# An attention and routed-expert block on one core: four edits to the turns that compute and send each group's places

## The chip, the cores and the metric

The kernel runs on one core of one Trainium2 chip. The metric is the device time of one execution in microseconds. The core has five engines with a queue each: TensorE (PE; its weight loads are listed as PEld), VectorE (DVE), ScalarE (ACT), GpSimd (POOL) and SyncE (SP, which issues DMAs). An engine works through its queue in order, and the queues meet in semaphores.

## The reference, cut to what matters

```
h   = layernorm(x) * (1 + ca) + sa                   # x: 8 batches x 1024 tokens x 128
q,k,v = project(layernorm(h))                        # 8 query heads of 64, one key and one value head
q,k = l2norm(q) * 4, l2norm(k) * 4
y   = softmax(q k^T) v @ Wout
x   = x + ga * layernorm(y)
h2  = layernorm(x) * (1 + cb) + sb
e   = argmax(softmax(h2 @ router_w^T))               # one of 8 experts for each of the 8192 tokens
x   = x + gb * (relu(h2 @ fc[e])^2 @ proj[e])
```

The argmax splits the tokens over the experts. The kernel sorts them: each token's row is written to a table in DRAM, in the region of its expert, at the next free place, and the expert products then run over blocks of 128 rows.

## The kernel before, in words

The work comes in 64 *turns* M, one for each tile of 128 tokens, eight for each batch (M = 8b + m), and eight *steps* s in a turn. A step is one attention unit: 512 queries of one head against 256 keys. In step X = 8M + s TensorE multiplies the values of unit X-2 (16 products for each of `probs` and `rest`, L1391 and L1394; all are called PV here), then computes the scores of unit X+2 (L1202); ScalarE takes the exponential (L665); VectorE forms `rest`, the part of a probability that bf16 drops (L1065, "the subtraction" below, one in each step). The order on every engine's queue is written out by hand in one function `macro(b, par, m)` per engine.

Around the attention units every turn carries, spread over its steps, the work of other tiles: normalising and projecting a tile of the next batch (L1208, L1212, L1214 on TensorE; `ss`, `zz`, `qn`, `qs`, `v_hl` on VectorE), and finishing an earlier one (output projection L1318, second layer norm, router logits L1330). GpSimd does the small powers that stand for a reciprocal square root (`rq` at L502, `rs` at L498 and L557), the sum of the two halves of an attention output (`o_sum`, L507) and its scaling (`o_all`, L513), and it issues the indirect DMAs that write rows to the table (`send_rows`, L487, 128 rows of 1552 bytes each). TensorE's step 5 turns `o_all` (L1362), and waits there, among others, for ScalarE's copy of the logits `lg` (L735). That copy stands on ScalarE's queue behind `v_hl` (L648), which needs `rq`, and one exponential.

Four tiles make a *group* for routing. Call the turns with m % 4 = 0, 1, 2, 3 turns **a, b, c, d**; they repeat as a cycle.

- At the end of turn b, VectorE makes the choices of the group: five instructions from `lg_max` to `chosen16` (L1147 to L1159), each waiting for the one before.
- In step 3 of turn c, TensorE counts ranks within the group into `ps_m0`: a product with `below`, three with `ones16` (L1335, L1338), and one that adds the counts of all earlier groups (`counted`, L1341).
- In step 4 of turn c, VectorE turns ranks into destinations (L1095 to L1106): `place` adds the region's base, `c_sum` counts the group, then a wait, `place_c` keeps the chosen expert's place, `counted` takes in `c_sum`, a wait, `dest` sums, a wait, `dest_i` converts. Behind them on the queue stand `t_a`, `yg`, `h_a`, `pay` and the next subtraction.
- GpSimd sends two tiles in turn c and two in turn d. On its queue the order in a turn is: `o_sum` of the unit pair before, `rq`, `o_all`, `rs`, **the two sends**, `o_sum` of this turn's pair, `o_all`, `rs` for the second layer norm.

After the 64 turns come a few more in which the last tiles finish while the first expert blocks begin, then the expert blocks alone.

Of the kernel before, what the change touches and what calls it, by code (L numbers as in the profile page):

```python
# [26 lines left out]
def build(nc, x, norm_g, wq, wkv, wout, out_g, router, fc, proj, c, wmod, out):  # L27
# [20 lines left out]
    CAP = NTOK + P  # L48
# [11 lines left out]
    with ExitStack() as ctx:  # L60
# [76 lines left out]
        place = sb("place", [P, GT, E])  # L137
# [127 lines left out]
        s_jr = sem("ranks_product")  # L265
        s_pl = sem("place_steps")
# [208 lines left out]
        def _(pool):  # L475
# [51 lines left out]

            def macro(b, par, m):
# [13 lines left out]
                if m % 4 in (2, 3) and known(M - 10, 0, NT) and not (after_last(b) and m == 6):  # L542
                    grp = group_of(b, m)
                    k0 = (m - 10) % PR if m % 4 == 2 else (m - 9) % PR
                    q0 = M - 10 if m % 4 == 2 else M - 9
                    for n in range(2):
                        send_rows(q0 + n, k0 + n, b, grp)
# [7 lines left out]
                if known(r1, 0, NT):  # L555
                    wait(pool, s_v2, 3 * (M + 10))
                    g.tensor_tensor(rs_3[:], zz[:, NQK + 1:NQK + 2], power[:, 0:1], ALU.pow).then_inc(s_r3, 1)  # L557
                finish_at(M, 4)
# [7 lines left out]
            def constants_1():  # L566
                for e in range(E):
                    g.memset(first_pref[:, e:e + 1], float(E - e))
                    g.memset(e_base[:, e:e + 1], float(e * CAP))
                for e in range(E):  # L570
                    g.memset(tri[:, e, 0:e + 1], 1.0)
                    if e + 1 < E:
                        g.memset(tri[:, e, e + 1:E], 0.0)
                g.memset(done[:], 0.0)
# [185 lines left out]
        def _(dve):  # L760
# [291 lines left out]
            def macro(b, par, m):  # L1052
# [6 lines left out]
                for s in range(NS):  # L1059
# [31 lines left out]
                    if s == 4:  # L1091
                        if m % 4 == 2 and known(r2, 3, NT + 1):
                            grp = group_of(b, m)
                            wait(dve, s_jr, grp + 1)
                            v.tensor_tensor(place[:], ps_m0[:, 0:GT * E].rearrange("p (t e) -> p t e", e=E),  # L1095
                                            e_base[:].rearrange("p (o e) -> p o e", o=1).broadcast_to([P, GT, E]),
                                            ALU.add)
                            v.tensor_reduce(c_sum[:], chosen16[:].rearrange("p t e -> p e t"), AX_X,
                                            ALU.add).then_inc(s_pl, 1)
                            dve.wait_ge(s_pl, 3 * grp + 1).then_inc(s_dgo, 1)  # L1100
                            v.tensor_tensor(place_c[:], place[:], chosen16[:], ALU.mult)
                            v.tensor_tensor(counted[:], counted[:], c_sum[:], ALU.add).then_inc(s_pl, 1)
                            dve.wait_ge(s_pl, 3 * grp + 2).then_inc(s_dgo, 1)
                            v.tensor_reduce(dest[:], place_c[:], AX_X, ALU.add).then_inc(s_pl, 1)
                            dve.wait_ge(s_pl, 3 * grp + 3).then_inc(s_dgo, 1)
                            v.tensor_copy(dest_i[:, m // 4, :], dest[:]).then_inc(s_dest, 1)  # L1106
# [29 lines left out]
                    if s == 7:  # L1136
# [7 lines left out]
                        if m % 4 == 1 and known(r2, 3, NT):  # L1144
# [16 lines left out]
                                            ALU.is_equal).then_inc(s_ch, 1)  # L1161
                    if final(b) and 3 <= m < 6:
                        early_map(NS * (m - 3) + s - 4)
# [9 lines left out]
        def _(pe):  # L1173
# [124 lines left out]
            def macro(b, par, m):  # L1298
                M = b * TB + m
                ta, t, r, r1, r2 = M + 9, M + 8, M - 4, M - 5, M - 6  # L1300
                for s in range(NS):
# [29 lines left out]
                    if s == 3 and m % 4 == 2 and known(r2, 3, NT + 1):  # L1331
# [5 lines left out]
                        for n in range(1, GT):  # L1337
# [4 lines left out]
                                  counted[:].rearrange("p (o e) -> p o e", o=1).broadcast_to([P, GT, E]),  # L1342
                                  start=False, stop=True, skip_group_check=True).then_inc(s_jr, 1)
# [92 lines left out]
```

## Time and profile before

| | |
|---|---|
| runs | 1320.17 us median of 3 (1319.38 to 1320.31) |
| profiled execution | 1318.95 us, of which the span from first to last instruction is 1317.2 us |
| TensorE busy in the span | 1268.1 us (96%) |
| VectorE | 1150.7 us (87%) |
| ScalarE | 917.8 us (70%) |
| GpSimd | 767.2 us (58%) |

Busy time excludes waits for semaphores. A TensorE that stands "busy" may still be held up, since the ends of its products are modelled; so the rows below also give the distances from one turn to the next. A window from one query projection (L1212) to the next is one turn of TensorE; the turns of VectorE are cut at the subtraction of step 0.

### The profile page before, as it was taken

To read this page: it belongs to the slowest core of one execution; us is meant where nothing else is said; L and a number is where in the kernel's file an instruction comes from. 1 tells how busy PE (TensorE), PEld (TensorE's weight loads), DVE (VectorE), ACT (ScalarE), POOL (GpSimd) and SP (SyncE) were. 2 spreads that over 40 slices of the span, in tenths; PEclk is the share of its full clock that TensorE was granted. 3 is DMA by queue.
4 is the path that set the end of the run, shared out by engine and by line. 5 is a ranking of instruction groups with operands and counts; after the bars stand their busy time and mean duration, and the time that the engine had idled before them with its cause. 6 is when DMAs were issued, how large, how long until landed. Compare 5 with 4: busy or idle time off the path is not lost.

```text
span 1317.2 us, 38118 instructions
## 1 busy us (share of the span) xinstructions
PE 1268.1 (96%) x13420; PEld 978.2 (74%) x13420; DVE 1150.7 (87%) x2656; ACT 917.8 (70%) x1572; POOL 767.2 (58%) x663
## 2 busy tenths in 40 slices
PE   5699999999999999999999999999999999899997
PEld 2377777777777777777777777777777777788996
DVE  6799999999999999999999999999999888665443
ACT  4577777777777777777777777777777666556664
POOL 4555565757565665656665747574657453555444
PEclk8599999999999999999999999999999999999999
DMA  2422211212121122212111212121212011145542
GB/s 67 93 67 58 65 50 43 56 30 50 38 53 42 46 52 50 46 45 50 44 45 32 52 44 58 34 58 39 58 32 54 16 34 46 40 129 153 166 127 64
DMA packets 137754, 76.55 MB, mean 58 GB/s; under 512 B 93625, under 2 KB 131150, under 8 KB 137568
## 3 DMA queue, kind: packets, MB, share of 16 engines
q1 hardware_dynamic: 130944, 56.99, 19.1%
q0 software_dynamic: 6624, 17.12, 3.8%
q8 instruction: 112, 1.84, 0.6%
q14 instruction: 74, 0.61, 0.2%
HBM read 34.37 MB, written 19.18 MB: 41 GB/s over the span
## 4 chain that ended last, share of the span: by engine, by line
PE 79%; DVE 11%; issue 6%; POOL 1%; ACT 1%; DMA 0%; DVEq 0%; POOLq 0%; SPq 0%; ACTq 0%
PE ps_s L1202 27%; PE ps_o L1391 15%; PE ps_o L1394 14%; PE ps_s L1286 5%; DVE rest L1065 4%; PE ps_m L1318 4%; PE ps_m L1212 3%; PE ps_s L1274 3%; PE ps_s L1276 2%; PE ps_m L1362 2%; DVE qn L813 1%; PE ps_m L1214 1%; DVE ss L804 1%; DVE st L766 1%; DVE qs L831 1%
## 5 line engine op out<-in xcount | busy, mean ns | idle before, releaser
L665 ACT ACTIVATE probs<-ps_s 128x1024 f32<-128x1024 f32 x512 | 524.0, 1024 | 189.8 <-PE ps_s L1202 189.5
L1065 DVE TENSOR_TENSOR rest<-probs 128x1024 bf16<-128x1024 f32 x512 | 634.4, 1242 | 5.4 <-ACT probs L665 4.3
L1202 PE MATMUL ps_s<-q_T,k_T 128*128 128x512 f16 x2048 | 528.2, 381 | 5.7 <-issue 5.7
L1391 PE MATMUL ps_o<-v_hl,probs 128*128 128x129 bf16 x4096 | 520.6, 220 | 1.7 <-DVE rest L1065 0.7
L1394 PE MATMUL ps_o<-v_hl,rest 128*128 128x129 bf16 x4096 | 520.3, 220 | 0.0
L1391 PEld LDWEIGHTS ps_o<-v_hl,probs 128*128 128x128 bf16 x4096 | 401.4, 99 | 47.5 <-ACT o_raw L718 23.9
L1394 PEld LDWEIGHTS ps_o<-v_hl,rest 128*128 128x128 bf16 x4096 | 400.9, 98 | 13.8 <-issue 0.3
L507 POOL TENSOR_TENSOR o_sum<-o_raw 128x256 f32<-128x256 f32 x128 | 152.6, 1192 | 285.6 <-ACT o_raw L718 285.0
L1202 PEld LDWEIGHTS ps_s<-q_T,k_T 128*128 128x128 f16 x2048 | 180.0, 98 | 128.8 <-issue 8.8
L502 POOL TENSOR_TENSOR rq<-zz,power 128x10 f32<-128x10 f32 x64 | 163.1, 2549 | 33.7 <-DVE zz L806 33.3
L513 POOL TENSOR_TENSOR o_all<-o_sum,o_rin 128x256 f32<-128x256 f32 x128 | 101.8, 795 | 68.2 <-DVE o_rin L1073 36.5
L487 POOL DMA_INDIRECT routed_rows<-pay,dest_i x64 | 98.7, 1543 | 55.7 <-issue 55.4
L718 ACT COPY o_raw<-ps_o 128x516 f32<-128x516 f32 x128 | 75.2, 588 | 59.4 <-PE ps_o L1394 59.3
L487 POOL DMA_INDIRECT out_dram<-qkv,tok_i x71 | 70.0, 986 | 70.6 <-DVE qkv L1047 65.1
L498 POOL TENSOR_TENSOR rs<-ve,power 128x2 f32<-128x2 f32 (+1 forms) x78 | 85.1, 1091 | 16.1 <-DVE ve L774 15.8
L557 POOL TENSOR_TENSOR rs<-zz,power 128x1 f32<-128x1 f32 x64 | 77.6, 1213 | 12.9 <-DVE zz L774 11.4
L1286 PE MATMUL ps_s<-pj_T,probs 128*128 x568 | 79.7, 284 | 0.2
L1274 PE MATMUL ps_s<-hT,fc_sb 128*128 128x128 bf16 x568 | 75.0, 223 | 2.0 <-DVE hT_lo L1034 1.4
L1212 PE MATMUL ps_m<-wq_sb,hT_a 128*128 128x512 f32 x128 | 72.8, 652 | 3.9 <-ACT hT_a L624 3.9
L1276 PE MATMUL ps_s<-hT_lo,fc_sb 128*128 128x128 bf16 x568 | 74.5, 217 | 0.0
L1318 PEld LDWEIGHTS ps_m<-wout_sb,oT 128*128 128x128 f32 x512 | 66.8, 192 | 8.5
L813 DVE TENSOR_TENSOR qn<-qkv,rq 128x576 f32<-128x576 f32 x64 | 71.1, 1110 | 2.3 <-POOL rq L502 2.2
(180 smaller groups left out, 1556.7 us busy)
## 6 DMA issues: line engine op xcount, KB each, us to landing
q_T<-routed_rows SPq DMA_DIRECT2D x71, 194.0 KB, 2.5
x_in<-in_L_attn_x_dram SPq DMA_DIRECT2D x64, 64.0 KB, 2.3
x_res<-in_L_attn_x_dram SPq DMA_DIRECT2D x64, 64.0 KB
pay<-mod_rows SPq DMA_DIRECT2D x64, 64.0 KB, 3.2
pj_in<-n_L_ffn_expert_proj_dram SPq DMA_DIRECT2D x8, 256.0 KB, 3.9
fc_sb<-in_L_ffn_expert_fc_dram SPq DMA_DIRECT2D x8, 256.0 KB, 4.0
routed_rows<-filler SPq DMA_DIRECT2D x8, 194.0 KB, 3.4
rows_f<-mod_rows SPq DMA_DIRECT2D x8, 192.0 KB, 3.5
```

The costliest lines, as they stand in the source:

```text
L487: return g.indirect_dma_start(dst, bass.IndirectOffsetOnAxis(ap=idx, axis=0), src, None, **bounds)
L502: g.tensor_tensor(rq[:], zz[:, 0:NQK + 1], power[:, 0:NQK + 1], ALU.pow).then_inc(s_rq, 1)
L507: g.tensor_tensor(o_sum[:], o_raw[:, um, :, 0:DH], o_raw[:, um, :, DH:2 * DH], ALU.add).then_inc(s_osum, 1)
L665: a.activation(probs[:, k % RING, :], ps_s[:, k % 2, :, :].rearrange("p k n -> p (k n)"), ACT.Exp).then_inc(s_exp, 1)
L1065: v.tensor_tensor(rest[:, s % RING, :], pr, top(pr), ALU.subtract).then_inc(s_rest, 1)
L1202: last = te.matmul(ps_s[:, s2 % 2, jc, :], k_T[:, kp, part, ch * P:(ch + 1) * P], q_T[:, kp, half, h, :], start=(part == 0), stop=(part == 1))
L1212: te.matmul(ps_m0[:, 0:INNER], hT_a[:], wq_sb[:], start=True, stop=True).then_inc(s_jq, 1)
L1274: te.matmul(ps_s[:, 0, j % 2, c4 * P:(c4 + 1) * P], wc, top(hT[:, j % 2, :]), start=(n == 0), stop=False)
L1286: last = te.matmul(ps_s[:, 1, j % 2, 0:D], act2[:, j % 2, c4 * P:(c4 + 1) * P], wd[:, c4 * D:(c4 + 1) * D], start=(c4 == 0), stop=(c4 == H ...
L1318: last = te.matmul(ps_m0[:, 0:D], oT[:, j, :], wout_sb[:, j, :], start=(j == 0), stop=(j == INNER // P - 1))
L1391: te.matmul(o, top(probs[:, s1 % RING, :])[:, cols_], vv, start=(jj == 0 and jc == 0 and it % 2 == 0), stop=False, skip_group_check=True)
L1394: last = te.matmul(o, rest[:, s1 % RING, cols_], vv, start=False, stop=(jj == 3 and jc == 1), skip_group_check=True)
```

## The change

Four edits, and one size that goes with them:

1. TensorE adds the region's base: a further product `ones16` x `base16` in step 3 of turn c (128 times e * CAP / 128). CAP, the size of a region, is rounded up from 8320 to 9216 rows so that e * CAP / 128 is exact in bf16. VectorE's `place` goes; `place_c` reads the product from PSUM.
2. `c_sum` moves from step 4 of turn c to the end of turn b, behind `chosen16`, with its own semaphore.
3. VectorE's chain of places keeps two of its three waits.
4. GpSimd's two sends of turns c and d move from the middle of the turn's queue to its end, behind the `rs` of the second layer norm (not after the last batch, where they stay).

```
-    CAP = NTOK + P
+    CAP = 8 * P * ((NTOK + P + 8 * P - 1) // (8 * P))
...
+            def send_two(b, m, M):
+                grp = group_of(b, m)
+                k0 = (m - 10) % PR if m % 4 == 2 else (m - 9) % PR
+                q0 = M - 10 if m % 4 == 2 else M - 9
+                for n in range(2):
+                    send_rows(q0 + n, k0 + n, b, grp)
...
                 finish_at(M, 2)
-                if m % 4 in (2, 3) and known(M - 10, 0, NT) and not (after_last(b) and m == 6):
-                    ...
+                if after_last(b) and m in (2, 3):
+                    send_two(b, m, M)
...
                     g.tensor_tensor(rs_3[:], zz[:, NQK + 1:NQK + 2], power[:, 0:1], ALU.pow).then_inc(s_r3, 1)
+                if m % 4 in (2, 3) and known(M - 10, 0, NT) and not after_last(b):
+                    send_two(b, m, M)
...
+                    g.memset(base16[:, e:e + 1], float(e * CAP // P))
...
                             wait(dve, s_jr, grp + 1)
-                            v.tensor_tensor(place[:], ps_m0[:, 0:GT * E]..., e_base[:]..., ALU.add)
-                            v.tensor_reduce(c_sum[:], chosen16[:]..., AX_X, ALU.add).then_inc(s_pl, 1)
-                            dve.wait_ge(s_pl, 3 * grp + 1).then_inc(s_dgo, 1)
-                            v.tensor_tensor(place_c[:], place[:], chosen16[:], ALU.mult)
-                            v.tensor_tensor(counted[:], counted[:], c_sum[:], ALU.add).then_inc(s_pl, 1)
-                            dve.wait_ge(s_pl, 3 * grp + 2).then_inc(s_dgo, 1)
+                            v.tensor_tensor(place_c[:], ps_m0[:, 0:GT * E]..., chosen16[:], ALU.mult).then_inc(s_pl, 1)
+                            wait(dve, s_cs, grp + 1)
+                            v.tensor_tensor(counted[:], counted[:], c_sum[:], ALU.add)
+                            dve.wait_ge(s_pl, 2 * grp + 1).then_inc(s_dgo, 1)
                             v.tensor_reduce(dest[:], place_c[:], AX_X, ALU.add).then_inc(s_pl, 1)
...
                                             ALU.is_equal).then_inc(s_ch, 1)
+                            wait(dve, s_ch, grp + 1)
+                            v.tensor_reduce(c_sum[:], chosen16[:]..., AX_X, ALU.add).then_inc(s_cs, 1)
...
                         te.matmul(ps_m0[:, 0:GT * E], ones16[:], counted[:]...,
+                                  start=False, stop=False, skip_group_check=True)
+                        te.matmul(ps_m0[:, 0:GT * E], ones16[:], base16[:]...,
                                   start=False, stop=True, skip_group_check=True).then_inc(s_jr, 1)
```

## Rows read from the trace of the kernel before

**Rows 1.** Windows of eleven cycles, M = 8 to 51, their sum: window, PE, PEld, DVE, ACT, POOL.
```profile
sum 756.58, PE 751.72 PEld 569.61 DVE 727.38 ACT 557.28 POOL 471.92; mean PE 68.34 PEld 51.78 DVE 66.13 ACT 50.66 POOL 42.90
```

**Rows 2.** Windows of single TensorE turns b, c, d of one cycle, M = 33 to 35.
```profile
621.44:638.38 16.94, 16.94 (x182) 12.96 (x180) 16.00 (x34) 12.70 (x21) 8.76 (x8) 1.00 0.18 45
638.38:655.59 17.21, 17.21 (x186) 13.00 (x185) 16.37 (x41) 12.68 (x21) 10.01 (x8) 1.00 0.19 44
655.59:673.17 17.58, 17.22 (x181) 12.87 (x180) 17.07 (x37) 12.56 (x21) 15.15 (x11) 1.00 0.28 73
```

**Rows 3.** Timeline of TensorE, turns c and d: start, us, line, tile, [idle before].
```profile
646.01 0.18 PE L1341 MATMUL ps_m<-counted,ones 128*128 128x32 bf16 x1
646.04 0.22 PE L1391 MATMUL ps_o<-v_hl,probs 128*128 128x129 bf16 x1
...
653.81 0.23 PE L1391 MATMUL ps_o<-v_hl,probs 128*128 128x129 bf16 x1
...
667.20 0.63 PE L1362 MATMUL ps_m<-ident,o_all 128*128 128x128 f32 x4 [0.36 <-issue]
```

**Rows 4.** Timeline of VectorE, turns a, c and d of that cycle.
```profile
617.16 1.21 DVE L1065 TENSOR_TENSOR rest<-probs 128x1024 bf16<-128x1024 f32 x1
618.29 0.75 DVE L820 SCALAR_TENSOR_TENSOR v_hl<-qkv,rq,v_hl 128x64 bf16<-128x64 f32 x1
...
623.36 1.22 DVE L1065 TENSOR_TENSOR rest<-probs 128x1024 bf16<-128x1024 f32 x1
...
650.24 0.18 DVE L1095 TENSOR_TENSOR place<-ps_m,e_base 128x32 f32<-128x32 f32 x1
...
651.10 0.18 DVE L1104 TENSOR_REDUCE dest<-place_c 128x4 f32<-128x32 f32 x1
...
651.54 0.35 DVE L791 SCALAR_TENSOR_TENSOR t_a<-x_in,mv,rows_x 128x128 f32<-128x128 f32 x1
...
652.54 1.22 DVE L1065 TENSOR_TENSOR rest<-probs 128x1024 bf16<-128x1024 f32 x1
...
654.67 1.21 DVE L1065 TENSOR_TENSOR rest<-probs 128x1024 bf16<-128x1024 f32 x1
...
659.19 1.21 DVE L1065 TENSOR_TENSOR rest<-probs 128x1024 bf16<-128x1024 f32 x1
...
662.70 1.22 DVE L1065 TENSOR_TENSOR rest<-probs 128x1024 bf16<-128x1024 f32 x1
```

**Rows 5.** Timeline of ScalarE in turn d.
```profile
665.78 0.35 ACT L648 ACTIVATE v_hl<-qkv,rq 128x64 bf16<-128x64 f32 x1 [1.57 <-POOL rq L502]
...
666.94 0.15 ACT L735 COPY lg<-ps_m 128x8 f32<-128x8 f32 x1
```

**Rows 6.** Timeline of GpSimd over the cycle.
```profile
617.79 1.17 POOL L507 TENSOR_TENSOR o_sum<-o_raw 128x256 f32<-128x256 f32 x1 [2.12 <-ACT o_raw L718]
...
622.12 1.47 POOL L557 TENSOR_TENSOR rs<-zz,power 128x1 f32<-128x1 f32 x1 [0.30 <-DVE zz L774]
626.96 1.74 POOL L507 TENSOR_TENSOR o_sum<-o_raw 128x256 f32<-128x256 f32 x1 [3.36 <-ACT o_raw L718]
628.65 1.96 POOL L502 TENSOR_TENSOR rq<-zz,power 128x10 f32<-128x10 f32 x1
...
654.99 1.73 POOL L487 DMA_INDIRECT routed_rows<-pay,dest_i  x1 [0.30 <-issue]
...
662.87 2.88 POOL L502 TENSOR_TENSOR rq<-zz,power 128x10 f32<-128x10 f32 x1 [0.42 <-DVE zz L806]
```

**Rows 7.** Groups of instructions by line: busy us, mean ns, idle before.
```profile
L1098 DVE TENSOR_REDUCE c_sum<-chosen 128x8 f32<-128x32 bf16 x16 | 3.1, 195 | 0.0
L1101 DVE TENSOR_TENSOR place_c<-place,chosen 128x32 f32<-128x32 f32 x16 | 3.1, 193 | 2.3
```

**Rows 8.** Timeline of GpSimd in the setup, the instruction behind the constants.
```profile
11.62 0.55 POOL L498 TENSOR_TENSOR rs<-ve,power 128x1 f32<-128x1 f32 x1 [0.79 <-DVE ve L774]
```

**Rows 9.** All sends, line L487: ns min/median/max, first and last start.
```profile
L487 POOL DMA_INDIRECT routed_rows<-pay,dest_i x64: 956/1710/2096, 240.2 to 1204.8; - x64
```

More of the change, by code:

```diff
@@ L136, in build @@
         c_sum = sb("c_sum", [P, E])
-        place = sb("place", [P, GT, E])
+        base16 = sb("base16", [P, E], BF16)
         place_c = sb("place_c", [P, GT, E])
@@ L265, in build @@
         s_jr = sem("ranks_product")
+        s_cs = sem("group_counted")
         s_pl = sem("place_steps")
@@ L541, in macro @@
                 finish_at(M, 2)
-                if m % 4 in (2, 3) and known(M - 10, 0, NT) and not (after_last(b) and m == 6):
[L543 to L547, printed above, removed]
+                if after_last(b) and m in (2, 3):
+                    send_two(b, m, M)
                 if after_last(b) and m == 6:
@@ L1094, in macro @@
                             wait(dve, s_jr, grp + 1)
[L1095 to L1099, printed above, removed]
-                            dve.wait_ge(s_pl, 3 * grp + 1).then_inc(s_dgo, 1)
-                            v.tensor_tensor(place_c[:], place[:], chosen16[:], ALU.mult)
-                            v.tensor_tensor(counted[:], counted[:], c_sum[:], ALU.add).then_inc(s_pl, 1)
-                            dve.wait_ge(s_pl, 3 * grp + 2).then_inc(s_dgo, 1)
+                            v.tensor_tensor(place_c[:], ps_m0[:, 0:GT * E].rearrange("p (t e) -> p t e", e=E),
+                                            chosen16[:], ALU.mult).then_inc(s_pl, 1)
+                            wait(dve, s_cs, grp + 1)
+                            v.tensor_tensor(counted[:], counted[:], c_sum[:], ALU.add)
+                            dve.wait_ge(s_pl, 2 * grp + 1).then_inc(s_dgo, 1)
                             v.tensor_reduce(dest[:], place_c[:], AX_X, ALU.add).then_inc(s_pl, 1)
-                            dve.wait_ge(s_pl, 3 * grp + 3).then_inc(s_dgo, 1)
+                            dve.wait_ge(s_pl, 2 * grp + 2).then_inc(s_dgo, 1)
                             v.tensor_copy(dest_i[:, m // 4, :], dest[:]).then_inc(s_dest, 1)
@@ L1161, in macro @@
                                             ALU.is_equal).then_inc(s_ch, 1)
+                            wait(dve, s_ch, grp + 1)
+                            v.tensor_reduce(c_sum[:], chosen16[:].rearrange("p t e -> p e t"), AX_X,
+                                            ALU.add).then_inc(s_cs, 1)
                     if final(b) and 3 <= m < 6:
@@ L1342, in macro @@
                                   counted[:].rearrange("p (o e) -> p o e", o=1).broadcast_to([P, GT, E]),
+                                  start=False, stop=False, skip_group_check=True)
+                        te.matmul(ps_m0[:, 0:GT * E], ones16[:],
+                                  base16[:].rearrange("p (o e) -> p o e", o=1).broadcast_to([P, GT, E]),
                                   start=False, stop=True, skip_group_check=True).then_inc(s_jr, 1)
```

## The prediction

> **What bounds the kernel now.** The page's first part comes first: it shows TensorE busy for nearly the whole span and VectorE not far behind, so either could set the pace, and a share of the whole cannot say which. Next, windows of whole cycles of four turns: eleven of them take 756.58 us [rows 1], 68.78 each. Then windows of single TensorE turns: turn b takes 16.94 (turn a the same), turn c 17.21, turn d 17.58 [rows 2]. In turn b TensorE is busy for the whole window, so I take 16.94 as its own work. The rank products of turn c follow each other and the next PV by 0.03 (646.01 to 646.04, [rows 3]), five of them some 0.14. Four turns of pure TensorE work are then 4 x 16.94 + 0.14 = 67.90, and 0.88 of a cycle is waiting. Twelve cycles lie between the first group (turn 10) and the last turn with projections (turn 55): 12 x 0.88 = 10.6 us is the most that the change can win there. The last batch has no `rq`, and the expert blocks keep their order.
>
> Now where the 0.88 arises. In turn c the PV at 653.81 [rows 3] starts as the subtraction of step 5 ends (652.54 + 1.22 = 653.76, [rows 4]): VectorE is late, and TensorE loses 17.21 - 16.94 - 0.14 = 0.13. In turn d it loses 17.58 - 16.94 = 0.64 in front of the `o_all` products at 667.20. Their wait goes back over ScalarE: `lg` ends at 667.09, one exponential behind `v_hl`, which had stood 1.57 waiting for `rq` [rows 5]; `rq` ends at 662.87 + 2.88 = 665.75 [rows 6]. So from the end of `rq` to TensorE's products is 1.45, and **the end of `rq` in turn d sets the end of the cycle**. This `rq` ends 6.56 behind VectorE's first subtraction of the turn (659.19, [rows 4]). It takes 2.88 where the one at 628.65 takes 1.96: it was issued just behind the subtraction of 662.70 and does not get on until that one ends. The cycle hangs on two numbers: when VectorE begins turn d (659.19), and how long after that `rq` ends (6.56).
>
> **The change part by part.**
>
> *The chain of places (edits 1 to 3).* From `place` to `t_a` it takes 651.54 - 650.24 = 1.30 [rows 4]. Afterwards it starts with `place_c`, 0.19 long, and a wait that costs 2.3 / 16 = 0.14 [rows 7]; `counted` fits beside that wait; from `dest` to `t_a` remains 651.54 - 651.10 = 0.44. Sum 0.77, 0.53 saved. No row has `place_c` on PSUM; `place` read PSUM in 0.18, so it costs between nothing and some hundredths more; I take nothing. `c_sum` is added to turn b: 0.195 and some 0.03 for its wait, 0.22; behind it waits the first subtraction of turn c. Its own count is ready long before step 4. VectorE gains 0.53 - 0.22 = 0.31 by `t_a`.
>
> *The base product* costs TensorE 0.03 a group, 0.4 us in twelve; below nothing it cannot go, and no more than its 0.18 of row 646.01 (2.2 us). I take 0.03, and it vanishes wherever TensorE waits for `rq` anyway. The eight constants extend GpSimd's setup, which ends 0.79 before the next instruction is wanted [rows 8]; I take zero, and at worst some tenths once, if that gap were too short. A larger CAP moves the same bytes: zero.
>
> *The sends leave the middle of turns c and d.* Two costs go and one comes. Today they keep `o_sum` back, which then collides with VectorE's last steps: from the step-5 subtraction of turn c to the first of turn d is 659.19 - 652.54 = 6.65. In turn a, without sends, the same stretch is 623.36 - 617.16 = 6.20, one collision included: `o_sum`, issued at 617.79, runs against `v_hl`, 0.75 for half the row of a 0.35 `t_a` [rows 4, 6]. In turn c `o_sum` would come a little before that stretch, since ScalarE runs further ahead there, and meet `t_a` to `pay`. I charge it once: bounds zero and 0.74 (the longest it could hold VectorE, by `v_hl`); I take the 6.20 with it. VectorE then begins turn d at 652.54 - 0.31 + 6.20 = 658.43, 0.76 earlier.
>
> What comes: the sends now stand between `rs` and the `o_sum` and `rq` of the *next* turn. In the pattern of turn a, `rs` ends at 622.12 + 1.47 = 623.59, 0.23 after the next turn's first subtraction (623.36). A send is issued 0.30 behind what precedes it (the idle time of the row at 654.99). How long does a send take? 0.96 at least, 1.71 at the median, 2.10 at most [rows 9]. The one at 654.99 was issued 0.32 behind a subtraction (654.67) and ended at 656.72, 0.84 after that one's end: it gets going when the subtraction lets go. Let D be the first subtraction of a turn. First send: issued D + 0.5, held until the subtraction ends at D + 1.22, done by D + 2.1. Second: issued D + 2.4, inside the subtraction of step 1 (D + 1.46 to 2.67), done at D + 3.5. The subtraction of step 2 starts at D + 3.51 (662.70 - 659.19), and `o_sum` comes in the same moment. Turn b shows what follows: `o_sum` issued at 626.96, just behind the subtraction of 623.36 + 3.51 = 626.87, takes 1.74, and `rq` ends at 628.65 + 1.96 = 630.61, which is D + 7.25. So `rq` slips from D + 6.56 to D + 7.25.
>
> *Sum.* In turn d `rq` ends at 658.43 + 7.25 = 665.68 instead of 665.75: 0.07 a cycle, 0.8 us in twelve. Turn a, behind the sends of turn d, ends in the D + 7.25 of turn b, which TensorE survives without a wait. SP's queue is passed by nothing. The four DMAs of a cycle land later by half a turn, and their rows' buffers are used again three turns on. In the tail the sends keep their place; VectorE gains 0.3 twice, off the path: 0. Against the profiled execution: 1318.95 - 0.8 = 1318.1. That execution lies 1.2 below the median of the runs, so for the median 1320.17 - 0.8 = 1319.4.
>
> A rule of the Trainium skill speaks for a better outcome. Its page "SBUF — State Buffer", section "Who interferes with whom", holds that a tensor_tensor with both inputs in SBUF takes only the read side of the ports shared with GpSimd, and infers that descriptor generation, which writes, is not stalled by it. By that rule every send would take 0.96 here and be done by D + 2.7, ahead of the subtraction, which is the first rival below. The trace disagrees: the median send takes 1.71 beside these subtractions.
>
> **The rivals.**
>
> *First: the sends are over in time.* If both run at 0.96 they end at 0.5 + 0.96 + 0.3 + 0.96, D + 2.7; `o_sum` slips in before the step-2 subtraction and `rq` stays at D + 6.56. Turn d then no longer waits: `rq` comes 0.76 earlier against a wait of 0.64. If `o_sum` still pushes back the step-5 subtraction of turn c, TensorE keeps 0.3 to 0.4 of waiting there and 0.88 shrinks by some 0.45: 12 x 0.45 = 5.4, 1315 us. If that collision is missing as well, nearly all goes: 1311. The same results if `o_sum` costs VectorE nothing in turn c, even with slow sends (`rq` 0.5 earlier: 6 us). For it: the minimum of 0.96. Against: the 654.99 send, issued in the very position the second send will have.
>
> *Second, on the slower side: GpSimd misses its slot.* If the sends take 2.10 each, they end at 0.5 + 2.1 + 0.3 + 2.1 = D + 5.0, after the step-2 subtraction (D + 4.73). The point that decides is `o_sum` being done before the subtraction of step 3 at D + 5.7. Just before it, `rq` ends near D + 7.6: 0.35 - 0.07 = 0.3 a cycle, 1323. Behind it, `rq` waits out another subtraction and ends near D + 8.8: 1.5 in turn d and some 1.2 in turn a, 12 x 2.7 = 32, 1352. For it: `rs` and two sends fill the end of a turn whose VectorE is never idle. Against: the first send starts with nearly a whole subtraction to wait, then has 0.2 before the next.
>
> *Third: the edits don't shorten anything*, because `place_c` waits for TensorE instead. The ranks are done at 646.19, four microseconds before 650.24; 2%, 1320.
>
> **How the numbers follow.** My forecast has 52%: the two shifts cancel. It is a difference of 0.76 and 0.69, each good to some 0.2, so its own range is 1316.5 to 1322. A measurement tells 0.2%, 2.6 us, from no change; of the 52% I put 37 within that, 8 faster, 7 slower. The first rival has 32%, all faster. The second has 14%, 9 for its mild and 5 for its heavy form, all slower. The third 2%. Faster 40%, the same 39%, slower 21%. The range runs from 1311, the near full gain, to 1325, past the mild form of the second rival; some 8% lie below and as many above.
>
> **What would show it.** VectorE's chain from `place_c` to `t_a` at 0.75 to 0.8; turn c beginning 0.2 later relative to TensorE; its stretch from step 5 to turn d near 6.2; sends ending 3.5 after the first subtraction of turns d and a; `rq` there ending at D + 7.25; turn d of TensorE still near 17.5 with `o_all` waiting for `lg`. I am wrong if turn d falls to 17.0, if sends take 0.96 beside subtractions, or if `rq` ends past D + 7.6.

## The result and the profile after

The changed kernel takes 1324.78 us (median of nine runs, 1323.04 to 1325.91), the kernel before in the same session 1320.31: a ratio of 1.0030, 95% interval 1.0021 to 1.0040. It is slower by 4.5 us; the forecast was 0.8 us faster. The kernel before has two levels of its own: of its 77 executions whose clock is on record 55 took 1318.98 to 1321.67 us, at a mean granted clock of 0.983 to 0.985, and 22 took 1322.04 to 1323.67, 21 of them at 0.980 to 0.982 or 0.992 to 0.993.

I cut the profiled execution at the first PV product of turn 8, at that of turn 56 (twelve cycles later) and at the end of the last PV: setup, cycles, last batch, tail. Windows of the kernel before (window, its length, busy time of PE, PEld, DVE, ACT, POOL with instructions, granted clock, DMA share, GB/s):

```profile
197.58:1021.66 824.08, 818.85 (x8697) 620.51 (x8695) 792.26 (x1708) 606.50 (x1004) 512.70 (x385) 1.00 0.20 46
...
1144.59:1317.22 172.63, 157.27 (x1852) 146.63 (x1852) 83.05 (x379) 103.77 (x235) 84.90 (x91) 0.98 0.43 122
```

The same two of the kernel after:

```profile
199.31:1025.16 825.85, 821.20 (x8710) 619.25 (x8707) 800.28 (x1697) 603.10 (x1004) 498.85 (x384) 1.00 0.20 46
...
1148.13:1323.91 175.78, 160.31 (x1854) 149.85 (x1854) 83.31 (x377) 103.81 (x235) 85.60 (x92) 0.97 0.41 122
```

Of the 6.7 us between these two executions 1.7 lie in the setup, 1.8 in the cycles, 3.2 in the tail. The setup varies between executions of one kernel (in a second profile of the changed kernel, a0 below, it is 0.9 longer than before, and in b3, which differs from it in its last four sends alone, 0.2), so the cycles and the tail are what has to be explained: +1.8 where -0.8 was forecast, and +2.4 to +3.2 where nothing was. The row of VectorE is the one to look at: its busy time in the cycles grew by 8.0 us, although the change took work off it.

Turns b, c and d of TensorE, and the sum of the eleven cycles, in the views of [rows 2] and [rows 1], but cut at the first PV of each turn (5.6 us behind the query projection, where those are cut):

```profile
629.19:646.13 16.94, 16.94 (x182) 12.96 (x180) 16.39 (x38) 12.68 (x21) 8.94 (x8) 1.00 0.18 42
646.13:663.76 17.63, 17.39 (x189) 12.94 (x187) 17.02 (x39) 12.56 (x21) 10.80 (x9) 1.00 0.16 37
663.76:681.23 17.47, 17.30 (x183) 12.87 (x181) 16.91 (x34) 12.56 (x21) 12.63 (x10) 1.00 0.22 60
```

```profile
sum 758.25, PE 753.94 PEld 568.40 DVE 734.66 ACT 554.20 POOL 458.37; mean PE 68.54 PEld 51.67 DVE 66.79 ACT 50.38 POOL 41.67
```

Turn d won 0.11 (17.58 to 17.47; its median over the eleven cycles went from 17.59 to 17.30), turn c lost 0.42 (17.21 to 17.63; the median from 17.28 to 17.64). VectorE in turns b, c, d and the a that follows, beside [rows 4]:

```profile
629.21 0.62 DVE L814 SCALAR_TENSOR_TENSOR zz<-clamp,zz,ss 128x9 f32<-128x9 f32 x1
...
643.61 0.21 DVE L1167 TENSOR_REDUCE c_sum<-chosen 128x8 f32<-128x32 bf16 x1
...
652.80 0.18 DVE L1103 TENSOR_TENSOR place_c<-ps_m,chosen 128x32 f32<-128x32 f32 x1
...
653.13 0.19 DVE L1108 TENSOR_REDUCE dest<-place_c 128x4 f32<-128x32 f32 x1
...
653.57 0.35 DVE L799 SCALAR_TENSOR_TENSOR t_a<-x_in,mv,rows_x 128x128 f32<-128x128 f32 x1
...
654.10 0.86 DVE L806 SCALAR_TENSOR_TENSOR h_a<-t_a,rs,rows_x 128x128 f32<-128x128 f32 x1
...
655.08 1.21 DVE L1073 TENSOR_TENSOR rest<-probs 128x1024 bf16<-128x1024 f32 x1
...
660.80 1.22 DVE L1073 TENSOR_TENSOR rest<-probs 128x1024 bf16<-128x1024 f32 x1
...
664.18 0.29 DVE L814 SCALAR_TENSOR_TENSOR zz<-clamp,zz,ss 128x9 f32<-128x9 f32 x1
664.40 1.78 DVE L1073 TENSOR_TENSOR rest<-probs 128x1024 bf16<-128x1024 f32 x1
...
681.25 0.94 DVE L814 SCALAR_TENSOR_TENSOR zz<-clamp,zz,ss 128x9 f32<-128x9 f32 x1
```

Four of these instructions are longer than their kind, each beside an `o_sum` of GpSimd: `zz` at 629.21 (0.62 instead of 0.23), `h_a` at 654.10 (0.86 instead of 0.34), the step-2 subtraction at 664.40 (1.78 instead of 1.22) and `zz` at 681.25 (0.94). The step-2 subtraction is as long in every turn d of the twelve cycles (1.78 to 1.81). GpSimd in the same stretch, beside [rows 6], shows that `o_sum` itself took no harm; it ran in 0.73 to 0.74:

```profile
629.08 0.73 POOL L508 TENSOR_TENSOR o_sum<-o_raw 128x256 f32<-128x256 f32 x1 [3.01 <-ACT o_raw L726]
...
654.08 0.73 POOL L508 TENSOR_TENSOR o_sum<-o_raw 128x256 f32<-128x256 f32 x1 [1.78 <-ACT o_raw L726]
...
661.22 1.73 POOL L488 DMA_INDIRECT routed_rows<-pay,dest_i  x1 [0.18 <-issue]
663.26 1.06 POOL L488 DMA_INDIRECT routed_rows<-pay,dest_i  x1 [0.30 <-issue]
664.34 0.74 POOL L508 TENSOR_TENSOR o_sum<-o_raw 128x256 f32<-128x256 f32 x1
665.03 2.99 POOL L503 TENSOR_TENSOR rq<-zz,power 128x10 f32<-128x10 f32 x1
...
681.41 0.74 POOL L508 TENSOR_TENSOR o_sum<-o_raw 128x256 f32<-128x256 f32 x1
```

In [rows 5] `v_hl` waited 1.57 for `rq`; it still waits 1.31, and in turn c TensorE stands 0.24 for the step-5 subtraction, where the prediction had found a loss of 0.13. ScalarE, then TensorE:

```profile
668.06 0.35 ACT L656 ACTIVATE v_hl<-qkv,rq 128x64 bf16<-128x64 f32 x1 [1.31 <-POOL rq L503]
```

```profile
656.35 0.23 PE L1401 MATMUL ps_o<-v_hl,probs 128*128 128x129 bf16 x1 [0.24 <-DVE rest L1073]
```

The lines of [rows 7] and the sends of [rows 9] after the change (min/median/max in ns); `place_c`, which now reads PSUM, takes 0.18 instead of 0.19, and the median send takes 1.06 instead of 1.71:

```profile
L1167 DVE TENSOR_REDUCE c_sum<-chosen x16: 207/208/211, 230.5 to 1201.1; 128x8 f32<-128x32 bf16 x16
```

```profile
L1103 DVE TENSOR_TENSOR place_c<-ps_m,chosen x16: 175/177/183, 239.7 to 1204.5; 128x32 f32<-128x32 f32 x16
```

```profile
L488 POOL DMA_INDIRECT routed_rows<-pay,dest_i x64: 958/1058/2186, 248.1 to 1210.5; - x64
```

### The profile page after: what moved, and what is told of

Read it like the earlier page. It is cut to its first block, busy times and chain, and to the rows that moved or that the text cites. A ratio compares the mean times of both kernels' runs of the same rounds, so it can differ in the third digit from the quotient of the medians.

```text
span 1323.9 us, 38126 instructions
## 1 busy us (share of the span) xinstructions
PE 1274.7 (96%) x13436; PEld 980.3 (74%) x13436; DVE 1157.7 (87%) x2640; ACT 914.5 (69%) x1572; POOL 754.3 (57%) x671
## 4 chain that ended last, share of the span: by engine, by line
PE 67%; DVE 18%; issue 10%; ACT 2%; POOL 2%; DMA 0%; DVEq 0%; POOLq 0%; SPq 0%; ACTq 0%
PE ps_s L1209 22%; PE ps_o L1401 12%; PE ps_o L1404 12%; DVE rest L1073 7%; PE ps_s L1293 5%; PE ps_m L1325 3%; PE ps_m L1219 3%; PE ps_s L1281 3%; PE ps_s L1283 2%; DVE qn L821 2%; PE ps_m L1372 1%; ACT probs L673 1%; DVE ss L812 1%; DVE st L774 1%; DVE qs L839 1%
## 5 line engine op out<-in xcount | busy, mean ns | idle before, releaser
L508 POOL TENSOR_TENSOR o_sum<-o_raw 128x256 f32<-128x256 f32 x128 | 136.3, 1065 | 265.5 <-ACT o_raw L726 264.9
L503 POOL TENSOR_TENSOR rq<-zz,power 128x10 f32<-128x10 f32 x64 | 173.9, 2717 | 33.7 <-DVE zz L814 31.0
L514 POOL TENSOR_TENSOR o_all<-o_sum,o_rin 128x256 f32<-128x256 f32 x128 | 91.5, 715 | 137.3 <-DVE o_rin L1081 107.5
L562 POOL TENSOR_TENSOR rs<-zz,power 128x1 f32<-128x1 f32 x64 | 90.5, 1414 | 18.3 <-DVE zz L782 17.8
L488 POOL DMA_INDIRECT routed_rows<-pay,dest_i x64 | 87.3, 1365 | 16.1 <-issue 15.8
```

The costliest lines, as they stand in the source:

```text
L488: return g.indirect_dma_start(dst, bass.IndirectOffsetOnAxis(ap=idx, axis=0), src, None, **bounds)
L503: g.tensor_tensor(rq[:], zz[:, 0:NQK + 1], power[:, 0:NQK + 1], ALU.pow).then_inc(s_rq, 1)
L508: g.tensor_tensor(o_sum[:], o_raw[:, um, :, 0:DH], o_raw[:, um, :, DH:2 * DH], ALU.add).then_inc(s_osum, 1)
```

## The experiments

Twelve kernels were run. This table has each one's median, its ratio to the kernel before timed beside it, and from its profile the setup, the twelve cycles (VectorE's busy time in them behind the stroke) and the tail. The last batch is 122.9 to 123.0 in all but c3 and c4 (124.7).

```
                        us      ratio   95% interval     setup   cycles / VectorE    tail
before (profiled)                                        197.58  824.08 / 792.26    172.63
after                  1324.78  1.0030  1.0021 1.0040    199.31  825.85 / 800.28    175.78
a0 after, again        1324.42  1.0027  1.0017 1.0036    198.46  825.98 / 800.41    175.02
a1 places only         1318.81  0.9986  0.9977 0.9995    198.37  820.32 / 791.48    174.06
a2 sends only          1326.70  1.0044  1.0029 1.0059    198.53  829.33 / 801.68    174.59
a3 region only         1320.15  1.0002  0.9993 1.0012    198.30  823.98 / 792.15    172.84
b1 sends a turn later  1315.32  0.9958  0.9944 0.9971    198.21  818.12 / 778.89    174.15
b2 rq first            1329.03  1.0062  1.0047 1.0076    198.88  830.28 / 797.58    174.91
b3 last sends mid-turn 1323.85  1.0026  1.0016 1.0035    197.75  825.85 / 800.29    175.54
b5 one send a turn     1317.01  0.9968  0.9955 0.9981    199.43  818.36 / 785.36    174.47
b6 o_sum behind zz     1321.49  1.0003  0.9994 1.0012    198.36  823.05 / 786.65    174.93
c1 quarter o_sum       1315.84  0.9965  0.9952 0.9978    198.73  818.22 / 786.62    173.84
c3 before, 1.7 added   1323.17  1.0016  1.0008 1.0025    198.83  824.01 / 792.19    173.84
c4 after, 1.7 added    1325.75  1.0039  1.0024 1.0054    198.17  825.89 / 800.33    174.12
```

**Which edit costs: a0 to a3.** a0 is the changed kernel once more. a1 has edits 1 to 3, with the sends in the middle of their turns as before; a2 has the moved sends alone; a3 the larger region alone:

```diff
 a1, against the changed kernel
-                if after_last(b) and m in (2, 3):
+                if m % 4 in (2, 3) and known(M - 10, 0, NT) and not (after_last(b) and m == 6):
                     send_two(b, m, M)
...
-                if m % 4 in (2, 3) and known(M - 10, 0, NT) and not after_last(b):
-                    send_two(b, m, M)
 a3, against the kernel before
-    CAP = NTOK + P
+    CAP = 8 * P * ((NTOK + P + 8 * P - 1) // (8 * P))
```

> The changed kernel once more, unaltered, to see what of its 4.5 us lies where. In its profile the twelve cycles were only 1.8 us longer than before, the stretch ahead of turn 8 was 1.7 and the stretch behind the last attention unit 3.1 longer. Theory A (VectorE pays for o_sum in turns d and a; what lies outside the cycles is one execution's accident, TensorE's granted clock in the setup and at the start of the tail): the cycles are again near 68.84 us each, and the two outer stretches fall back to within 1 us of before in this profile; the timed runs then leave some 2.5 us unexplained. Theory C (the larger region or the setup costs time in every execution): the outer stretches are again 1.5 and 3 us longer. Time by either: 1324.8.

> Edits 1 to 3 (base on TensorE, c_sum in turn b, one wait fewer) with the sends left in the middle of turns c and d. Theory A (the moved sends are the whole loss): VectorE begins turn d 0.31 us earlier and rq still ends 6.56 after that, so a cycle shrinks by 0.3 to 68.4, 12 x 0.3 = 3.7 us: 1316.6. Theory B (the longer end of turn b is the loss, since VectorE has no slack there): turn c of TensorE grows to about 17.6 as in the changed kernel, a cycle grows by 0.2 to 0.4: 1323 to 1325. Theory C (region, setup): 1316.6 + 2.7 = 1319.3.

> Edit 4 alone: the sends close turns c and d, the chain of places and the region stay as before. Theory A: all of the loss and the 0.31 a cycle that edits 1 to 3 give back: 68.67 + 0.17 + 0.31 = 69.15 a cycle, some 6 us over before, 1326. In the trace o_sum of turns d and a starts 3.5 after the first subtraction and stretches the subtraction of step 2 or zz by 0.5 to 0.7. Theory B: no loss from the sends: 1318 to 1320. Theory C: 1324.

> The kernel before with regions of 9216 instead of 8320 rows and nothing else. Theories A and B: same instructions, same bytes, 1320.3. Theory C: the part of the loss that is not in the cycles comes with it, 1323.

a1's cycles are 3.8 us shorter than before's, twelve times the 0.31 that the prediction worked out for VectorE's chain; a2's are 5.2 us longer; a3's are the same. The sum of a1 and a2, +1.5, is near the +1.8 of the whole change. So the loss in the cycles is the sends' alone, and the edits of the places do what they were worked out to do. Outside the cycles neither theory held. a0's setup and tail are 0.9 and 2.4 longer than before's, where Theory A had both within 1 and Theory C had 1.5 and 3; the region of Theory C costs nothing (a3). And a1's time, 1318.81, is 2.2 over the 1316.6 of Theory A: its tail is 1.4 longer than before's.

**Who is stretched: b2 and c1.** b2 takes `rq` ahead of the `o_sum` that stands behind the sends in turns d and a; c1 leaves the order and makes that `o_sum` a quarter as long, by leaving out three of its four groups of columns.

```diff
 b2
+                rq_first = m % 4 in (3, 0) and not after_last(b) and known(M - 1, 0, NT)
+                if rq_first and known(t, 0, NT):
+                    rsqrt_qk(t)
                 if known(M - 1, 0, NT):
...
-                if known(t, 0, NT):
+                if known(t, 0, NT) and not rq_first:
 c1, in sum_o
+                nt = 1 if um == 1 and ((u + 1) // 2) % 4 in (3, 0) else HT
-                g.tensor_tensor(o_sum[:], o_raw[:, um, :, 0:DH], o_raw[:, um, :, DH:2 * DH], ALU.add)...
+                g.tensor_tensor(o_sum[:, 0:nt], o_raw[:, um, 0:nt, 0:DH], o_raw[:, um, 0:nt, DH:2 * DH], ALU.add)...
```

> The changed kernel with one exchange on GpSimd in turns d and a: rq goes ahead of the o_sum that follows the sends. In the changed kernel that o_sum starts at the same moment as the step-2 subtraction of turn d (1.78 instead of 1.22 us long) and beside the zz of turn a (0.94 instead of 0.23). Theory A (VectorE, which has no idle time left in any turn, pays for the GpSimd instruction that is laid beside it): without the tie turns c and d together give back 0.5 to 1.2 us, twelve cycles 6 to 14 us: 1310 to 1318 us. Rival B (rq is only held by a later subtraction, as before, and o_sum stretches another VectorE instruction two steps on; what is won in one place is lost in the next): 1322 to 1326 us, with the twelve cycles at 824 to 827. A third way: norm_o, now behind rq, comes too late for ScalarE's o_raw and TensorE's product: over 1326.

> The changed kernel; the o_sum of o_raw buffer 1 in turns d and a adds only one of its four groups of columns (its output is wrong there), so that the instruction that meets the step-2 subtraction of turn d and the zz of turn a is a quarter as long, in the same place with the same waits. Theory A (VectorE pays for that o_sum and has nothing to spare): step 2 of turn d falls from 2.76 to about 2.2 to 2.4 us, step 1 of turn a from 2.77 to about 2.1 to 2.4, and the twelve cycles shrink by 5 to 10 us: 815 to 821 us, the time 1314 to 1320. Rival (the stretched instructions are beside the path, or the loss of the cycles is in turn c's own o_sum): cycles at 824 to 826, the time 1323 to 1325.

b2 missed what Theory A gave for it; its time is that of the third way, over 1326, but what comes too late is `rs`, for VectorE. The tie is gone, the step-2 subtractions are back at 1.22, but everything behind `rq` on GpSimd comes later, and `o_all` and `rs` now run beside the subtraction of step 4 (1.63). VectorE and GpSimd of turn d:

```profile
671.41 1.63 DVE L1076 TENSOR_TENSOR rest<-probs 128x1024 bf16<-128x1024 f32 x1
...
673.64 0.35 DVE L1123 SCALAR_TENSOR_TENSOR yg<-y_o,rs,rows_f 128x128 f32<-128x128 f32 x1 [0.33 <-POOL rs L499]
```

```profile
669.75 1.12 POOL L508 TENSOR_TENSOR o_sum<-o_raw 128x256 f32<-128x256 f32 x1
...
671.92 1.68 POOL L499 TENSOR_TENSOR rs<-ve,power 128x2 f32<-128x2 f32 x1
```

`rs`, which `yg` and `h_a` need, ends at 673.60; VectorE stands 0.33 for it. Step 4 of turn d takes 3.51 instead of 2.13 (medians). c1 went as Theory A has it: 7.6 us out of the cycles, 8 to 9 out of the time. But the shorter `o_sum` did more than be short. It arrives as late as the full one did (3.53 behind the first subtraction) and this time it is held; in turn d:

```profile
660.04 1.22 DVE L1075 TENSOR_TENSOR rest<-probs 128x1024 bf16<-128x1024 f32 x1
660.05 1.39 POOL L509 TENSOR_TENSOR o_sum<-o_raw 128x64 f32<-128x64 f32 x1
```

So c1 shows that VectorE pays for this `o_sum` and that the cycles hang on it; it doesn't tell length from order of arrival.

**Order of arrival alone: b6.** The changed kernel with one wait more, nothing shortened:

```diff
 b6
                     mm = (m - 1) % TB
+                    if m % 4 in (3, 0) and known(t, 0, NT):
+                        wait(pool, s_z, t + 1)
                     sum_o(2 * M - 1, 1)
```

> The changed kernel whole, with one wait more: in turns d and a GpSimd's o_sum behind the sends also waits for the zz of that turn, which VectorE ends 0.1 us later than the sends end. Nothing is shortened or left out; only the order of arrival at the step-2 subtraction (3.52 us behind VectorE's first) is turned round: o_sum after it instead of 0.05 us before it. Theory A (who comes first decides who is stretched; the sends as such cost VectorE nothing): o_sum is held to the end of the subtraction and takes 1.5 to 1.7 us, zz is back at 0.23 and the subtraction at 1.22 in both turns, rq still ends 7.25 us behind the first subtraction, and the twelve cycles take 818 to 819 us: 1315.5 to 1317. Rival (VectorE pays for each o_sum somewhere, and o_sum, 0.7 us later, pushes rq, rs and o_all into the next steps): 822 to 827 us for the cycles, 1320 to 1325.

In turn d (M = 35, first subtraction at 658.40), VectorE and then GpSimd:

```profile
661.78 0.23 DVE L816 SCALAR_TENSOR_TENSOR zz<-clamp,zz,ss 128x9 f32<-128x9 f32 x1
661.93 1.22 DVE L1075 TENSOR_TENSOR rest<-probs 128x1024 bf16<-128x1024 f32 x1
...
665.73 1.17 DVE L823 TENSOR_TENSOR qn<-qkv,rq 128x576 f32<-128x576 f32 x1 [0.21 <-POOL rq L503]
```

```profile
662.10 1.64 POOL L508 TENSOR_TENSOR o_sum<-o_raw 128x256 f32<-128x256 f32 x1 [0.18 <-DVE zz L816]
663.70 1.99 POOL L503 TENSOR_TENSOR rq<-zz,power 128x10 f32<-128x10 f32 x1
```

`o_sum`, coming 0.17 behind the subtraction instead of 0.06 ahead of it, is held to its end (1.64 instead of 0.74), and `zz` and the subtraction have their own lengths again: 0.23 and 1.22. VectorE's busy time falls by 13.6 us, as in c1. So who comes first decides who is stretched: that part of Theory A is shown. The size that I gave for it was wrong: 823.05, not 818 to 819, and both the cycles and the time lie in the rival's ranges. What the rival says of `rq` holds: it now ends 7.29 behind the first subtraction (663.70 + 1.99 - 658.40), 0.4 later than in c1, and holds `qn` for 0.21; TensorE's turn d stays at 17.29. That is where the prediction had the end of `rq`, and the cycles are 1.0 shorter than before's where it said 0.8. In part that is luck: turn d takes 17.29 where the prediction had it still near 17.5, and turn c 17.45 where it took 17.21 before and the prediction added nothing.

**A better place: b1 and b5.** Edits 1 to 3, and the sends one turn later, in the middle of turns d and a (b1), or one in the middle of each turn (b5):

```diff
 b1
+                if m % 4 in (3, 0) and known(M - 11, 0, NT) and not (after_last(b) and m > 0):
+                    send_late(b, m, M)
 b5
+                if known(M - 11, 0, NT) and not (after_last(b) and m > 1):
+                    send_next(m, M)
...
 both
-                if m % 4 in (2, 3) and known(M - 10, 0, NT) and not after_last(b):
-                    send_two(b, m, M)
```

> The chain of places, count and region base as changed, and the sends neither at the end of turns c and d nor in their middle, but in the middle of the next turn each (d and a), where nothing waits for the places any more. Theory A (what a send costs is what it is laid beside; turn c loses the wait of GpSimd for the places, and turn d gets two sends for two): cycles under the 820.3 us of the kernel with the places alone, the time 1312 to 1318 us. Rival (two sends in one turn fill GpSimd's slot there whichever turn it is, and turn a, which had no sends, now has them): the time of the kernel with the places alone, 1317 to 1320 us, or above it by what turn a loses, up to 1324.

> As the one before, with one send in the middle of each of the four turns instead of two in d and two in a. Theory A: a single send of 1 to 1.7 us fits beside one VectorE subtraction, no turn has GpSimd work over its length, and the cycle comes near four times TensorE's undisturbed 16.9 us or VectorE's mean turn: 1308 to 1316 us. Rival (VectorE paces all turns now, and every turn then has one stretched subtraction more): 1318 to 1326 us.

Both beat both kernels: b1 by 0.42% (0.29 to 0.56) against the kernel before, b5 by 0.32% (0.19 to 0.45), which puts b5's time between its Theory A and its rival. Nothing waits for the places there, and nothing stands between a turn's end and the next `o_sum`: in turn d of b1 it comes 2.84 behind the first subtraction, starting ahead of `zz` and the step-2 subtraction, `rq` ends at 6.56, and TensorE's turn d is 16.94. Turn c stays at 17.45, for there `o_sum` still runs into step 4 and `pay` takes 0.82 instead of 0.28. VectorE and then GpSimd of b1:

```profile
649.70 0.82 DVE L1136 TENSOR_TENSOR pay<-yg,x_res 128x128 f32<-128x128 f32 x1
...
656.17 1.22 DVE L1082 TENSOR_TENSOR rest<-probs 128x1024 bf16<-128x1024 f32 x1
```

```profile
659.01 0.73 POOL L508 TENSOR_TENSOR o_sum<-o_raw 128x256 f32<-128x256 f32 x1 [2.61 <-ACT o_raw L735]
659.85 2.88 POOL L503 TENSOR_TENSOR rq<-zz,power 128x10 f32<-128x10 f32 x1
```

**The tail: b3, c4, c3.** Behind the last PV the changed kernel was granted the lower clock. First eight microseconds of the tail, before and after:

```profile
1144.59:1152.59 8.00, 4.64 (x55) 3.69 (x55) 2.73 (x13) 4.86 (x13) 1.95 (x4) 1.00 0.01 2
```

```profile
1148.13:1156.13 8.00, 5.23 (x43) 4.58 (x44) 2.84 (x13) 3.71 (x11) 2.79 (x5) 0.76 0.14 51
```

At 1.00 the level is 2.4 GHz; a stretch of 1.2 GHz within the window brings the mean to 0.76. It fell in a pause of 1.23 us ahead of the router products, the third of the tail's pauses (0.68, 0.86, 1.23; before 0.68, 0.76, 1.26). b3 puts the sends of turns 62 and 63 back into mid-turn, which brings the 0.86 back to 0.76. c4 and c3 compute eight score products twice in the last batch, in the kernel after and before:

```diff
 b3
-                if after_last(b) and m in (2, 3):
+                if after_last(b) and m in (2, 3) or final(b) and m in (6, 7):
                     send_two(b, m, M)
...
-                if m % 4 in (2, 3) and known(M - 10, 0, NT) and not after_last(b):
+                if m % 4 in (2, 3) and known(M - 10, 0, NT) and not after_last(b) and not (final(b) and m in (6, 7)):
 c3, c4, in scores
-                for jc in range(2):
+                again = 2 if b == NB - 1 and m == 4 and s in (2, 5) else 1
+                for jc in [0, 1] * again:
```

> The changed kernel with only the four sends of the last two turns (M = 62 and 63) put back into the middle of their turns. The tail behind the last PV product took 172.6 to 172.8 us in the two kernels without moved sends and 174.6 to 175.8 in the three executions with moved sends, where the granted clock is 0.5 to 0.7 in the ten microseconds behind its first expert products. Theory T (the sends at the end of turn 63 delay the first VectorE step of the tail by 0.1 us, and TensorE, that much longer idle, gets the lower clock): the tail is back at 172.6 to 173.4 us with a clock of 1.00 there, and the time is 1.5 to 2.5 us shorter than the changed kernel's: 1322 to 1323. Rival (the lower clock comes from what the twelve cycles did before, or by chance): the tail stays at 174.5 to 176 us and the time at 1324 to 1325.

> The changed kernel with eight score products computed twice in one turn of the last batch (1.7 us of TensorE; the output stays the same). In the tail's first pauses the granted clock falls to 0.50 for 7 us in every profiled execution of kernels whose cycles are longer than before's, with pauses that are as long as before's. Theory P (whether the clock falls depends on the moment at which the pauses come, so a shift of 1.7 us is enough to change it): no fall in the tail, which is back at 172.6 to 173.6 us; the time is 0.5 us less to 0.3 us more than the changed kernel's although 1.7 us of work were added: 1323.9 to 1324.8. Rival (the fall comes from what the moved sends or the new work leave behind): the clock falls as before and the 1.7 us come on top: 1326.0 to 1326.5.

> The same eight products in the kernel before, nothing else changed. Theory P: shifted by 1.7 us, the pauses of the tail now meet the lower clock, as in the changed kernel: the tail takes 174.6 to 175.5 us and the time grows by more than was added, by 3.5 to 4 us: 1323 to 1324.5. Rival: the 1.7 us alone, 1321.3 to 1322.3, with a tail of 172.6 to 172.9.

The same window of b3, c4 and c3:

```profile
1146.57:1154.57 8.00, 5.30 (x43) 4.59 (x44) 2.77 (x13) 3.72 (x11) 1.99 (x4) 0.77 0.01 2
```

```profile
1148.77:1156.77 8.00, 4.57 (x52) 3.53 (x53) 2.80 (x13) 4.82 (x13) 2.75 (x5) 1.00 0.13 50
```

```profile
1147.49:1155.49 8.00, 5.31 (x43) 4.59 (x44) 2.73 (x13) 3.71 (x11) 1.94 (x4) 0.79 0.01 2
```

Theory T falls: b3 has before's pauses to the hundredth and the lower clock all the same. In c4, with the longer pause (0.86), the clock stays up; in c3, with the shorter (0.77), it falls. So neither the pause's length nor the moved sends explain it: with a shift of 1.7 us the fall is gone in one kernel and there in the other, as Theory P has it for the clock, in one profiled execution of each. Among the other kernels a1, a3 and b5 have no fall in this window (1.00), and b1 and c1, whose cycles are shorter than before's, have one (0.82 both).

The times agree only in part. c4's median is 1.0 to 1.3 us above the changed kernel's two medians for 1.7 us of added work (expected -0.5 to +0.3, the rival 1.7), but its six executions differ: three at a mean granted clock of 0.985 take 1323.94 to 1325.01, near the 1323.9 to 1324.8 of Theory P, and three at 0.984, 0.981 and 0.993 take 1326.50 to 1328.34, as the rival has it or more. c3 is 2.7 above the kernel before (expected 3.5 to 4, the rival 1.7): its fall was the shorter one, for the eight microseconds that follow are at 1.00 again, in the changed kernel at 0.82.

What the fall costs can be read at GpSimd's first output row: it is issued 11.04 behind the last PV before, 13.02 in the changed kernel and 13.06 in a0, but 11.11 in a1 and 11.21 in c4, which have no fall. That is 2.0 us. The further 1 us, which makes c4's tail 1.5 and a1's 1.4 longer than before's, comes in one step among the expert blocks: between the outputs of blocks 24 and 27 in a1, 18 and 21 in c4. In a0, the changed kernel once more, no such step is found, so it belongs to an execution and not to the change. Nor is the fall the change's alone. Compared at the same mean clock, 0.980 to 0.982, the 15 such executions of the changed kernel (median 1324.56, of 20) are 1.7 above the 17 of the kernel before (1322.91, of 77), near the 1.8 that the cycles lose. None of these 17 was profiled, so that their clock fell in the tail isn't shown; and what in the moment decides, and why the changed kernel meets it so much oftener, stays open.

## Why the prediction was wrong, step by step

The forecast missed by 5.3 us, -0.8 against +4.5. In the profiled executions 2.6 of that lie in the cycles, where a tie was priced by one of its two outcomes, and 2.4 to 3.2 in the tail, which was put at nothing. The measured time lies inside the stated range, at its slower end, but by luck: that end belonged to GpSimd missing its slot, which did not happen.

*What bounds the kernel.* The waits of TensorE were read rightly, but "VectorE not far behind" was left without a price. In the cycle M = 32 to 35 the stretched instructions of VectorE in the kernel after make 0.71 + 0.39 (`zz` in a, b), 3 x 0.48 (`v_hl` in a, b, d), 0.52 (`h_a`), 0.62 (`zz` and the subtraction of d): 3.7 us, where the same reckoning over the cycle's steps gives 2.7 before (0.56 for the subtraction of a, 2 x 0.48 for `v_hl`, 0.57 and 0.35 for `zz` and `t_f` in c, 0.25 for `zz` in d). And VectorE has hardly any time to spare. Its waits over the cycle (what for: us, times, longest), before and after:

```profile
DVE st L766 <- ACT y_o L727: 0.4, 1, 0.4
```

```profile
DVE ve L782 <- DVE mv L778: 0.2, 1, 0.2
```

Before, it waited 0.4 for ScalarE's `y_o` in turn b; after, only for itself. How much of a stretched instruction goes into the cycle depends on what else binds there: b6 and c1 take the same 13.6 us out of VectorE's busy time, but 2.8 and 7.6 out of the cycles, since in b6 `rq` still holds turn d.

*The chain of places* was right: 653.57 - 652.80 = 0.77, `c_sum` 0.21, and the 3.8 us of a1 are its 0.31 twelve times. The base product takes 0.03 (648.14 to 648.17 in TensorE's timeline). The region costs nothing (a3), and the constants show nothing: the setup is 198.37 with them in a1 and 198.30 without them in a3.

*The stretch from step 5 to turn d* was right in its end, not in its make-up: 660.80 - 655.08 = 5.72, and 0.52 for `h_a` just ahead of it, 6.24 against the 6.20 charged. But as the collision falls ahead of the step-5 subtraction, the PV that waits for it is held too, so TensorE's turn c grows; the sum had nothing for that. Only the first rival named this wait, as what would be left there. In b6, without the ties of turns d and a, turn c still takes 17.45 instead of 17.21.

*The sends* end where the prediction put them: first one held to the end of the subtraction (1.73), second one 1.06, done at 664.32, 3.52 behind the first subtraction of the turn (660.80). It said D + 3.5. The inference in the Trainium skill ("SBUF — State Buffer", "Who interferes with whom") that a tensor_tensor does not stall descriptor generation is contradicted here once more: 1.73 beside a subtraction, 0.96 at the least.

*The step that failed is the tie.* "The subtraction of step 2 starts at D + 3.51, and `o_sum` comes in the same moment. Turn b shows what follows." Turn b's `o_sum` came 0.08 behind the subtraction and was held. In turns d and a after the change it comes while `zz`, just ahead of the subtraction, is still running, is not held, and VectorE is stretched: 0.62 in d, 0.71 in a. The trace of before had this outcome too, in turn a of the same cycle, GpSimd and VectorE:

```profile
610.02 0.73 POOL L507 TENSOR_TENSOR o_sum<-o_raw 128x256 f32<-128x256 f32 x1 [3.22 <-ACT o_raw L718]
610.06 1.77 DVE L1065 TENSOR_TENSOR rest<-probs 128x1024 bf16<-128x1024 f32 x1
```

There `o_sum` came 0.04 ahead, and the subtraction took 1.77. I priced a tie by one of its two outcomes. With the other order forced (b6) the cycles come out at -1.0; the failed step is worth 825.85 - 823.05 = 2.8 us of the cycles.

*"Turn a survives without a wait"* failed with it. `rq` still ends at 668.02, D + 7.22, but VectorE's delays of d and a add up over the next turns: its lead at the start of turn c (from its first subtraction to TensorE's first PV) is 2.40 instead of 2.84, and the PV at 656.35 waits 0.24 for a subtraction. No rival of mine had VectorE pay for the tie. The slower one looked for GpSimd missing its slot; GpSimd kept it.

*The tail* is the second step that failed. "In the tail the sends keep their place; VectorE gains 0.3 twice, off the path: 0" looked at the order of the work alone. The tail cost 2.4 to 3.2 us in the profiled executions of the changed kernel: 2.0 go with the lower granted clock, and the step among the expert blocks varies between executions. Why the clock falls there stays open.

## What to carry to other kernels

Where two engines that get in each other's way arrive within a tenth of a microsecond, price both outcomes, and search the trace for an instance of each; the costs fall on different engines. Ask first which of the two has no idle time left: the sends were moved for the sake of TensorE's wait and took 8 us of busy time out of VectorE's reserve. Work that fits nowhere in its own turn may fit in the middle of the next, when its inputs are long there (b1).

## What the runs showed of the hardware

An `o_sum` (GpSimd, 128x256, f32) that starts 0.04 to 0.06 ahead of the subtraction (VectorE, 128x1024) runs in 0.73 to 0.74 and stretches it from 1.22 to 1.77 or 1.78; 0.08 to 0.17 behind it, it takes 1.64 to 1.74 and the subtraction keeps its length. Closer than that both happen: c1's quarter `o_sum`, starting up to 0.03 behind, is held in all twelve turns d (1.36 to 1.39), but in six turns a it runs in 0.32 to 0.34 and the subtraction takes 1.43. Small VectorE instructions fare worse: `zz`, nine columns wide, went from 0.23 to 0.94 beside it, `v_hl` from 0.27 to 0.75. And TensorE's granted clock can differ between two executions whose pauses are alike to the hundredth (1.00 in the kernel before, 0.77 in b3, over the first eight microseconds of the tail).
